# Selecting chunks by a transpose from PSUM, and a last layer on x2 before its normalisation, in an eight-core decoder layer

**Profiler page.** How to read it: one execution, slowest core, us unless ns; L and a number is a source line. 1 busy time by engine, 2 the same in 40 slices (tenths; PEclk the granted TensorE clock), 3 DMA queues, 4 the chain that set the end, 5 groups by cost and what they waited for, 6 DMA issues and landing times. The chain is left out here.

```text
span 177.7 us, 2644 instructions; the slowest of 8 cores (173.4 to 177.7 us)
## 1 busy us (share of the span) xinstructions
PE 159.4 (90%) x792; PEld 122.6 (69%) x792; DVE 135.6 (76%) x286; ACT 105.0 (59%) x252; POOL 108.5 (61%) x114
## 2 busy tenths in 40 slices
PE   7659999999999999999988978999999876959992
PEld 7548888779888777894953575787873445847550
DVE  1695562862689975979699789999999999996161
ACT  0600557999759898906899999979330145140400
POOL 8208615989618998267989799986051369180700
PEclk9987999999999999999999999999999999997999
DMA  5999892000000193000000000003000000000011
GB/s 138 234 312 304 176 345 99 2 2 0 0 4 0 63 393 140 0 0 0 2 0 2 0 4 0 0 0 118 4 0 0 2 0 2 4 0 0 2 59 59
DMA packets 3614, 10.97 MB, mean 62 GB/s; under 512 B 656, under 2 KB 1296, under 8 KB 2832
## 3 DMA queue, kind: packets, MB, share of 16 engines
q1 hardware_dynamic: 3600, 10.80, 19.5%
HBM read 10.28 MB, written 0.52 MB: 61 GB/s over the span
## 5 line engine op out<-in xcount | busy, mean ns | idle before, releaser
L432 POOL TENSOR_TENSOR oT<-oT,muls 128x448 f32<-128x448 f32 (+6 forms) x28 | 23.9, 853 | 15.0 <-DVE muls L1226 13.4
L423 POOL TENSOR_TENSOR prod<-rT,kd 128x512 f32<-128x512 f32 (+6 forms) x28 | 25.4, 920 | 6.0 <-ACT kd L612 4.5
L612 ACT ACTIVATE kd<-kT,wpow 128x16 f32<-128x16 f32 (+5 forms) x96 | 24.1, 331 | 2.4 <-POOL prod L423 2.3
L1235 DVE TENSOR_TENSOR_SCAN states<-wscan,states 128x544 f32<-128x544 f32 x16 | 22.6, 1434 | 3.5 <-ACT states L649 3.5
L1179 DVE SCALAR_TENSOR_TENSOR mix_sb<-xx,par,xnT 128x256 f32<-128x256 f32 x32 | 19.0, 659 | 1.9 <-POOL xx L385 0.9
L866 PE MATMUL hs<-prod,cc 128*128 128x512 f32 (+1 forms) x40 | 18.5, 555 | 1.8 <-DVE muls L1226 1.6
L893 PEld LDWEIGHTS st<-states,bdr 128*128 128x128 f32 x128 | 16.7, 190 | 4.0 <-issue 3.9
L351 POOL TENSOR_TENSOR rstd<-var,mhalf 128x1 f32<-128x1 f32 x14 | 8.9, 633 | 17.2 <-DVE var L1151 17.0
L893 PE MATMUL st<-states,bdr 128*128 128x128 f32 x128 | 17.9, 291 | 0.8 <-DVE oi L1244 0.6
L879 PEld LDWEIGHTS st<-vexp,bdk 128*128 128x128 f32 x128 | 15.5, 191 | 4.4 <-issue 3.0
L854 PE MATMUL pj<-mix_sb,w_r 128*128 128x256 f32 x64 | 15.9, 412 | 1.9 <-DMA w_r<-wrT 1.9
(11 more groups left out here) (132 smaller groups left out, 295.2 us busy)
## 6 DMA issues: line engine op xcount, KB each, us to landing
x_sb<-x SPq DMA_DIRECT2D x4, 256.0 KB, 6.5
w_r<-wrT SPq DMA_DIRECT2D x1, 1024.0 KB, 9.4
w_k<-wkT SPq DMA_DIRECT2D x1, 1024.0 KB, 12.3
w_v<-wvT SPq DMA_DIRECT2D x1, 1024.0 KB, 14.8
w_g<-wgT SPq DMA_DIRECT2D x1, 1024.0 KB, 20.2
w_r<-baseT SPq DMA_DIRECT2D x1, 1024.0 KB, 6.7
w_o<-woT SPq DMA_DIRECT2D x1, 1024.0 KB, 8.8
vctx<-ctxT SPq DMA_DIRECT2D x2, 512.0 KB, 6.5
```

Of the source, the lines that this page charges most:

```text
L423: ins = tt(tile(prod[:, k % RING, a:z], L - d), chunks(rT[:, at(n)])[:, :, d:L], src, ALU.mult)
L432: tt(o[:, :, d:L], o[:, :, d:L], tile(muls[:, mul_ring(n, j) % RING, a:z], L - d), ALU.add).then_inc(added, 1)
L612: ins = fn(tile(kd[:, k % 2, a + c * w:a + c * w + w], L - d), tile(kT[:, at(n), c, :], L)[:, :, 0:L - d], ACT.Copy, scale=by)
L1235: dve.tensor_tensor_scan(rows, wscan[:, c, :], rows, 0.0, ALU.mult, ALU.add).then_inc(s_ready, 1)
```

**Timings so far.**

- median of 3 runs: 177.76 us (177.26 to 195.99)
- profiled execution, its own time: 179.49 us
- its span, slowest core: 177.7 us (all cores 173.4 to 177.7)
- busy, TensorE / VectorE: 159.4 (90%) / 135.6 us (76%)
- busy, ScalarE / GpSimd: 105.0 (59%) / 108.5 us (61%)

**Reference program.**

```python
x = x + attn(layernorm(x))            # r,k,v,g projections of shifted mixes; per head of 32 channels:
                                      #   S = w*S + k_t v_t ; o_t = r_t (S + u k_t v_t)
                                      #   y = layernorm((o * sigmoid(g)) @ Wo.T) * ln_w + ln_b
x = x + wkv(layernorm(x), ctx)        # per channel: (sum e^(..) v + own v) / (sum e^(..) + own)
h = layernorm(x)
x = x + h @ base_w.T + base_b + 2 * lora(h, top2(softmax(h @ router_w.T + router_b)))
```

**Patch.**

1. `first_chunk`, `add_chunk` and `to_channels` give way to `turn`: one VectorE transpose of the whole PSUM bank (128x512) that writes all four candidates; `join` reads the right one through an access pattern.
2. The tables `wscan` and `xdecay` are filled on ScalarE.
3. The last layer's matmuls take x2T = transpose(x1) + yv, not normalised. The LoRA and router weights are centred by their column sums, and the base part is corrected with `colsum` times -mean*rstd; rstd is applied in `router` and `result`.
4. The loads and the calls of every engine come in a new order; `lnb`, `lnw`, the LoRA weights and x tile 3 load ahead of `w_k`, `lnb` ahead of `w_r`.

```diff
-            def first_chunk(n, c):
-                act.wait_ge(in_full, KT * n + c + 1)
-                after(act, oiT_ready, KT * (n - 1) + c + 1)
-                fn(tile(oi[:, c * P:(c + 1) * P], D), st4[c % BANKS][:, :, :, 0], ACT.Copy,
-                   scale=con["chunk"][:, 0:1]).then_inc(oi0_ready, 1)
...
-            def add_chunk(n, c, q):
...
-                stt(o, st4[c % BANKS][:, :, :, q], con["chunk"][:, q:q + 1], o, ALU.mult,
-                    ALU.add).then_inc(oi_ready[c % BANKS], 1)
-            def to_channels(n, c):
...
-                dve.transpose(oiT[:, w], oi[:, w]).then_inc(oiT_ready, 1)
+        by_turn = turned[:, 0:Q * N].rearrange("p (q c g j) -> p c q g j", q=Q, c=KT, g=GT)
+        picked = turned[:, :].rearrange("p (q x) -> p q x", x=TURN)[:, :, 0:N].rearrange(
+            "p q (m s) -> p m q s", s=D)[:, :, :, 0:L]
+            def turn(n, c):
+                dve.wait_ge(in_full, KT * n + c + 1)
+                after(dve, osum_ready, n)
+                dve.transpose(by_turn[:, c], st4[c % BANKS].rearrange("p g j q -> p q g j")).then_inc(turn_ready, 1)
             def join(n):
-                tt(o, o, oiT[:], ALU.add).then_inc(osum_ready, 1)
+                tt(o, o, picked, ALU.add).then_inc(osum_ready, 1)
...
+            def scan_tables():
+                act.wait_ge(tab_act, 10)
+                for c in range(KT):
+                    rows = wscan[:, c, :].rearrange("p (j n) -> p j n", n=NX)
+                    act.copy(rows[:, :, 1:NX], wpow[:, c, L:L + 1].unsqueeze(2).broadcast_to(
+                        [P, D, NX - 1])).then_inc(scan_tab, 1)
...
-            def transpose_x2n(n):
-                pe.wait_ge(x2n_ready, main(n) + 1)
+            def transpose_x1(n):
+                pe.wait_ge(x1_ready, n + 1)
                 pe.wait_ge(mul_done, SLOTS * TILES)
-                transposes(hs[n % 2], [cols(norm[:, n % 2, :], c) for c in range(KT)]).then_inc(x2nT_full, 1)
+                transposes(hs[n % 2], [cols(x_sb[:, n, :], c) for c in range(KT)]).then_inc(x1T_full, 1)
+            def sum_lora():
...
+                    ins = pe.matmul(pj[0][:, 0:P + NE], ones, a_sb[:, k, :], start=(k == 0), stop=(k == KT - 1))
+            def sum_base():
...
+                    ins = pe.matmul(pj[1][:], ones, w_sb["base"][:, k, :], start=(k == 0), stop=(k == KT - 1))
...
+            def centre_lora():
+                dve.wait_ge(asum_full, 1)
+                for k in range(KT):
+                    ins = stt(a_sb[:, k, :], pj[0][:, 0:P + NE], -1.0 / C, a_sb[:, k, :], ALU.mult, ALU.add)
+                ins.then_inc(centred, 1)
+            def x2_to_channels(n):
+                dve.wait_ge(x1T_full, main(n) + 1)
+                dve.wait_ge(yT_ready, main(n) + 1)
+                tt(x2T[:, n % 2], by_channel(hs[n % 2][:, :]), yv[:, n % 2], ALU.add).then_inc(x2T_ready, 1)
+            def fix(n):
...
+                stt(x_sb[:, n, :], colsum, sh3[:, n:n + 1], x_sb[:, n, :], ALU.mult, ALU.add).then_inc(fixed, 1)
...
             def result(n, h):
-                tt(x_sb[:, n, half(h)], x_sb[:, n, half(h)], pj[n % 2][:, half(h)], ALU.add).then_inc(out_ready, 1)
+                stt(x_sb[:, n, half(h)], pj[n % 2][:, half(h)], rstd[3][:, n:n + 1], x_sb[:, n, half(h)], ALU.mult,
+                    ALU.add).then_inc(out_ready, 1)
```

VectorE's list in the tail, from the last quotient on:

```diff
             quotient(3)
             router(2)
+            x2_to_channels(3)
             row_stats(3, 3)
             moments(3, 3)
             add_eps(3, 3)
+            negate(3, 2)
+            negate(3, 3)
+            router(3)
+            fix(2)
             result(2, 0)
             result(2, 1)
-            router(3)
+            fix(3)
             result(3, 0)
             result(3, 1)
```

More of the change, by code:

```diff
@@ L40 @@
 NX = NCH + 1
+TURN = N + L
 GT = P // D
@@ L162, in decoder_layer @@
         rstd = [sb(f"rstd{k}", [P, TILES]) for k in range(4)]
-        shift = {k: sb(f"shift{k}", [P, TILES]) for k in (2, 3)}
+        shift = {2: sb("shift2", [P, TILES])}
+        neg = {k: sb(f"neg{k}", [P, TILES]) for k in (2, 3)}
         vctx = sb("vctx", [P, TT, KT, P])
@@ L201, in decoder_layer @@
         shift_ready = {k: sem(f"shift_ready{k}") for k in shift}
+        neg_ready = {k: sem(f"neg_ready{k}") for k in neg}
         xn_ready, xnT_full, edge_ready, last_ready, xnT_ready, xx_ready, xb_ready = (sem(n) for n in (
@@ L311, in _ @@
             load_x(0)
+            load_params()
             load_x(1)
-            load_params()
             load_constants()
+            load_lnb()
             load_weight("r")
+            load_lnw()
+            load_lora()
+            load_positions()
+            load_x(3)
+            load_weight("k")
             load_x(2)
-            load_positions()
-            load_weight("k")
             load_weight("v")
-            load_x(3)
-            load_lnb()
-            load_lora()
             load_weight("g")
-            load_lnw()
+            load_base()
+            load_ctx(PREFIX)
+            load_wo()
             load_ffn_bias()
-            load_base()
-            load_wo()
-            load_ctx(PREFIX)
             load_ctx(MAIN)
+            load_up()
             store(2, 0)
@@ L452, in add_ffn_bias @@
                 pool.wait_ge(x2_ready, main(n) + 1)
-                pool.wait_ge(fb_ld, 32)
-                tt(x_sb[:, n, :], x_sb[:, n, :], baseb_sb[:], ALU.add).then_inc(bias_ready, 1)
+                pool.wait_ge(fb_ld, 16)
+                tt(x_sb[:, n, :], x_sb[:, n, :], baseb_sb, ALU.add).then_inc(bias_ready, 1)
             zeros()
@@ L461, in _ @@
             decayed_queries(0)
+            inverse_root(0, 2)
+            decayed_queries(1)
+            inverse_root(0, 3)
+            product(0, 0)
             decayed_keys(0)
-            product(0, 0)
             product(0, 1)
+            decayed_keys(1)
+            product(0, 2)
             add_ln_bias(0)
             add_ln_bias(1)
-            product(0, 2)
-            inverse_root(0, 2)
-            add(0, 1)
             product(0, 3)
             add_ln_bias(2)
-            decayed_keys(1)
-            inverse_root(0, 3)
+            product(0, 4)
+            add(0, 1)
+            add_ln_bias(3)
             shift_difference(2)
+            product(1, 0)
             shift_difference(3)
-            product(0, 4)
-            product(1, 0)
+            product(1, 1)
+            product(1, 2)
+            product(1, 3)
             add(0, 2)
-            decayed_queries(1)
-            product(1, 1)
             add(0, 3)
-            product(1, 2)
-            add_ln_bias(3)
             add(0, 4)
-            product(1, 3)
             product(1, 4)
@@ L488, in _ @@
             add(1, 2)
-            add(1, 3)
             decayed_keys(2)
+            decayed_queries(2)
             product(2, 0)
             product(2, 1)
-            decayed_queries(2)
             inverse_root(1, 0)
-            add(1, 4)
[L496 to L502, removed]
+            add(1, 3)
+            product(2, 2)
+            product(2, 3)
+            decayed_keys(3)
+            inverse_root(2, 0)
+            product(2, 4)
+            add(1, 4)
             add(2, 1)
             add(2, 2)
+            ones_matrix()
             product(3, 0)
+            later_terms(0)
             product(3, 1)
+            add(2, 3)
+            decayed_queries(3)
             inverse_root(1, 1)
-            add(2, 3)
             product(3, 2)
+            product(3, 3)
+            inverse_root(2, 1)
             add(2, 4)
             add(3, 1)
[L512 to L515, removed]
             later_terms(1)
             product(3, 4)
+            position_table(2)
             add(3, 2)
@@ L556, in tables, with decay_table @@
                 fn(ew[:], wneg[:], ACT.Exp).then_inc(tab_act, 1)
+            def scan_tables():
[4 more added lines that the diff above has]
+                        [P, D, NX - 1])).then_inc(scan_tab, 1)
+            def decay_table():
+                act.wait_ge(tab_act, 10)
+                act.copy(xdecay[:, :, 1:P + 1], ew[:, :].unsqueeze(2).broadcast_to([P, KT, P])).then_inc(xdecay_tab, 1)
             def evacuate_xnT(n):
@@ L650, in fetch_states, with mean_shift @@
                          st4[c % BANKS]).then_inc(sd_ready, 1)
-            def first_chunk(n, c):
-                act.wait_ge(in_full, KT * n + c + 1)
-                after(act, oiT_ready, KT * (n - 1) + c + 1)
-                fn(tile(oi[:, c * P:(c + 1) * P], D), st4[c % BANKS][:, :, :, 0], ACT.Copy,
-                   scale=con["chunk"][:, 0:1]).then_inc(oi0_ready, 1)
+            def mean_shift(k, n):
+                act.wait_ge(rstd_ready[k], place(k, n) + 1)
+                act.wait_ge(neg_ready[k], main(n) + 1)
+                fn(shift[k][:, n:n + 1], neg[k][:, n:n + 1], ACT.Copy,
+                   scale=rstd[k][:, n:n + 1]).then_inc(shift_ready[k], 1)
             def normalise(k, n):
```

(150 more changed lines are left out.)

385 lines of the change are left out of this document (157 added, 228 removed).

**Effect.** The kernel now needs 1.4% less time.

| | before | changed |
|---|---|---|
| median of 20 runs each | 178.03 us | 176.03 us |
| ratio, changed to before | | 0.986 (95% interval 0.984 to 0.989) |
| profiled execution, its own time | 179.49 us | 175.58 us |
| spans of the eight cores | 173.4 to 177.7 us | 170.0 to 173.6 us |

The change makes the kernel faster by 1.4%, about 2 to 2.5 us. 5.5 us were forecast.

The account below looks back on a forecast made before the run. TensorE was taken to bound the kernel until about 90 us, no engine to have much room to 120, VectorE's chain to decide the tail. Quotient 3-4 us earlier, 2-3 less after, 0.8 lost: 177.8 - 5.5 = 172.3 us, range 168 to 177.5.

Parts of the forecast that it names:

- 5.5 us were forecast: Whole kernel: the predicted gain, 177.8 - 5.5 = 172.3 us.
- against it 0.8 us at the start: Start of the kernel: 0.8 us lost, as 256 KB of bias go ahead of the first weight.
- the prediction's own sum: Whole kernel: last quotient 3 to 4 us earlier, 2 to 3 us less after it, 0.8 us lost at the start.
- some 5 us of VectorE's saving behind 90 us: Middle: of some 8 us VectorE gains, 2 us per tile, some 5 us lie behind 90 us, where it counts.
- a little more from waits: Before the last quotient: the rest of its 3 to 4 us gain comes from waits that disappear.
- 697 ns forecast: Selection on VectorE: 16 transposes of 128x512 at the existing one's 697 ns, about 11.2 us; steps of four cost little.
- the rival of 1.5 us: Selection: PSUM transposes take 1.5 us or more, adding 13 us to VectorE; kernel about 183 us; chance of slower 0.09.
- the last quotient: Tail: comes 3 to 4 us earlier, from 5 us saved, 2.5 us added before it, the rest from vanished waits.
- 2 to 3 us less: Tail, from the last quotient to the end: 2 to 3 us less.
- 2.5 us of new VectorE work: Ahead of the last quotient: 2.5 us added, where the tail's new VectorE work is about 6 us together.
- a gain over 2%: Whole kernel: faster by over 2%, chance 0.68; within 2% 0.23, slower 0.09.

**Why the prediction was wrong.**

**What was measured, and its main cause.** The kernel takes 0.986 (0.984 to 0.989) of its former time, 176.03 instead of 178.03 us. The selection by one transpose together with the new order of calls shortened the middle, from the first chunk states to the last state read, from 88.6 to 80.2 us. But the start gave 5.1 of these 8.4 us back: the first chunk states began at 45.9 instead of 40.7 us (medians of the cores), for the most part (3.6 us, up to the v projection) because the new order of the first loads starved TensorE. Putting that order of loads alone into the old kernel made its first chunk states 4.5 us later and the kernel 5.6 us slower (182.83 against 177.24 us); giving the changed kernel better-ordered loads, and nothing else, brought it to 173.71 us, 0.979 of the old time, and a third order with GpSimd's tables held back for the mixes to 173.60 us, 0.977. These two got only part of the start back: their first chunk states began at 44.1 and 43.7 us.

**The step that failed: "against it 0.8 us at the start".** The prediction counted 256 KB of bias ahead of the first weight, and nothing else; the start took 5.1 us. It missed four things, which the traces show:
- the small parameters went ahead of x tile 1, so the statistics of tile 1, and with them the r projection, came late: 13.4 instead of 11.0 us;
- the bias, the scale and the last-layer weights, about 0.8 MB, now stand ahead of w_k (the positions and one x tile did so before): the k projection started at 20.3 to 22.4 us, with up to 2.3 us of TensorE idle before it, where it used to start at about 18;
- after that idle time two of the eight cores ran the k projection partly at the lower clock and took 1.5 to 1.7 us longer for it (8.71 and 8.86 against 7.17 us);
- TensorE's list has more calls before the first chunk states (six head sums and four transposes, four head sums before): 17.3 instead of 15.8 us from the v projection to them. This 1.5 us is read from the timelines only; no run isolated it.

The second of these could have been seen in the diff: about 0.8 MB more ahead of w_k, at some 300 GB/s in the first slices of the page before, is 2.6 us by estimate. The terms of the prediction's own sum also add up to 4.2 to 6.2 us, with 5.2 in their middle, where it wrote 5.5.

**The middle: gain right, size and reason off.** The prediction put some 5 us of VectorE's saving behind 90 us, where it would count, and a little more from waits. The middle gained 8.4 us, and its place was right: from the last state read of tile 1 (83.7 us before, 92.3 us changed, on two typical cores) to that of tile 3 the time fell from 45.5 to 33.5 us, while the part ahead of it grew from 43.1 to 46.7 us. The transpose was costed rightly (697 ns forecast, 703 measured; the rival of 1.5 us did not come). The Trainium skill (SBUF — State Buffer, "Door 1: The DMA port swizzle") warns that non-contiguous PSUM access slows matmuls; this VectorE transpose, stepping by four, shows no such price. But a saving of busy time was not the reason by itself: with the transpose alone in the old order, the middle took 89.6 us on the die whose clock was undisturbed. VectorE's selection fell from 17.4 to 9.9 us there, and its mixes, which overlapped GpSimd's work more, grew from 9.0 to 13.5 us. With the new order and the old selection it took 95.8 us, part of that waits for first chunks whose places in ScalarE's list were not tuned. Only both together gave 80.2 us; how far either alone would get in a list tuned for it is not shown.

**The tail: right, the last quotient: not.** From the last reciprocal to the end 2 to 3 us less were forecast, 2.5 were measured. Ahead of it 2.5 us of new VectorE work were forecast, and from the last state read to the last reciprocal 2.2 us were added. But the last quotient was to come 3 to 4 us earlier and came 1.0 us earlier, since the late start moved everything behind it. Every kernel run with the new last layer took 16.5 to 16.6 us for this last stretch, every one with the old one 18.4 us or more; no run separated the new way of normalising from the new order of calls there.

**The slowest core.** On the median core of the profiled execution the sum is 3.6 us; the time shows 2.0 to 2.5. The start now depends more on when each core's loads land: the cores lie 3.6 us apart, the last to get w_k being the slowest. (Before they lay 4.3 us apart in the profiled execution, as one core had run its r projection partly at the lower clock.) In 15 executions of the changed kernel the slowest core's span had a median of 172.9 us and the median core's 171.3; in 14 of the old kernel they were 175.5 and 174.6 us. So the median core gained 3.3 us, the slowest 2.6. With the bias, scale and last-layer weights merely moved behind w_v the median core was as fast as in the changed kernel, and the time still 179.38 us, as one core took 176.3 us: its first mixes had run beside GpSimd's tables. With the better-ordered loads all cores lay within 1.7 us.

The range of 168 to 177.5 us held the time. The forecast of a gain over 2% did not come; with the loads in a better order the measured ratio is just past that, 0.979, but its interval (0.974 to 0.984) does not exclude less.

**What stays open.** How much of the middle's gain each of the many moved calls brings; whether the 1.5 us between the v projection and the first chunk states can be had back; and why the old order with the new transpose ran with some cores at a low clock every time.

**What to carry to other kernels.**

When a change reorders the first loads, add up the bytes and the small transfers ahead of each operand that TensorE will wait for, and compare with when it wanted that operand before; a late start moves the whole kernel where the middle is full. Judge by the slowest core's timeline, not a typical one: an order that works on most cores can cost on the one whose data come last. Where VectorE and GpSimd both read SBUF, time freed on one may only move its next operation beside the other's and be eaten there, so a faster operation and a new order have to be tried together.

**What the runs showed of the hardware.**

- Four VectorE mixes (128x256, two inputs in SBUF) took 1.66 us alone and 6.87 us beside three GpSimd operations of 6.36 us together; the longest single one took 2.56 us instead of 0.47. The GpSimd operations grew little: 1.89, 2.07 and 2.40 us, against 1.90, 1.89 and 2.35 us with VectorE idle or off that path.
- A VectorE transpose of 128x512 out of PSUM, stepping by four elements, took 703 ns, one out of contiguous SBUF 697 ns.
- Waits for a weight of 2.34 and 1.87 us were each followed by a k projection of 8.71 and 8.86 us; on the other cores waits of 1.54, 1.33 and 0.39 us were followed by one of 7.17 us. The other runs agree but for one wait: waits for a weight of 1.95, 2.02, 2.82, 2.99 and 3.56 us were followed by a projection of 8.55 to 8.86 us, waits of up to 1.73 us, and that one of 1.99 us, by a projection of 7.17 us. The longer waits were thus mostly paid for twice.
- The kernel with the transpose alone ran with some of its cores at a mean granted clock near 0.90 in six executions of six: four, two, eight, two, four and six cores, in pairs. In the one with a profile their clock was full up to 90 us and 0.81 or less from there to the end. The kernel before, on the same chip in the same minutes, took 176.81 to 178.24 us.
